# Attention rows of a graph network: one interleaved broadcast transfer per group and four buffers, in place of two transfers and two buffers

**Trace summary.** The page is one execution under the profiler, slowest core; times in us unless marked ns, Lnnn a source line. Parts: engine busy times, 40 slices in busy tenths (PEclk is TensorE's granted clock), DMA queues, the critical chain, the costliest instruction groups (busy, mean ns, idle before and its releaser), DMA issues.

```text
span 6209.3 us, 124760 instructions
## 1 busy us (share of the span) xinstructions
PE 4434.2 (71%) x26532; PEld 3536.9 (57%) x26536; DVE 3649.8 (59%) x10995; ACT 1762.8 (28%) x5600; POOL 3799.6 (61%) x3352
## 2 busy tenths in 40 slices
PE   3444437999928989987677777777736777777774
PEld 2444437999918888887455555555523434444432
DVE  5555576555574444445655555555546666667675
ACT  0000000000001111111466566566623444444442
POOL 4666778720007777776488888888835555555550
PEclk6555555555555555555888888889869999999996
DMA  5777644532204332232144444444434343434340
GB/s 118 166 167 164 172 117 140 164 105 74 66 23 119 78 77 77 77 77 65 17 36 36 36 36 35 35 36 36 36 68 130 107 109 107 108 107 108 106 108 17
DMA packets 418009, 536.36 MB, mean 86 GB/s; under 512 B 87248, under 2 KB 317210, under 8 KB 417933
## 3 DMA queue, kind: packets, MB, share of 16 engines
q0 software_dynamic: 213152, 301.19, 25.6%
q10 hardware_dynamic: 71712, 108.82, 7.5%
q1 hardware_dynamic: 133069, 125.61, 6.6%
HBM read 408.30 MB, written 126.99 MB: 86 GB/s over the span
## 4 chain that ended last, share of the span: by engine, by line
PE 30%; DMA 18%; POOL 16%; issue 14%; DVE 8%; ACT 6%; ACTq 6%; SPq 1%; DVEq 0%; POOLq 0%
POOL ACCB L443 11%; DMA acc_dram<-GR,ARENA 11%; PE WIDE L596 8%; PE WIDE L766 8%; DMA ACCB<-rows_dram 6%; ACT ACCB L794 5%; POOL acc_dram L452 4%; ACTq L319 4%; PE WIDE L598 3%; PE WIDE L707 2%; PE WIDE L532 2%; PE WIDE L689 2%; DVE T L980 1%; PE WIDE L634 1%; ACTq L794 1%
## 5 line engine op out<-in xcount | busy, mean ns | idle before, releaser
L452 POOL DMA_INDIRECT acc_dram<-GR,ARENA x830 | 1284.2, 1547 | 351.4 <-ACT GR L794 221.1
L469 POOL DMA_INDIRECT ARENA<-p_dram,SRCI x830 | 795.6, 959 | 630.3 <-DVE ARENA L1487 378.8
L435 POOL DMA_INDIRECT GR<-h_dram,SRCI x830 | 885.7, 1067 | 354.1 <-issue 236.0
L443 POOL DMA_INDIRECT ACCB<-h_dram,SRCI x830 | 807.8, 973 | 276.3 <-issue 251.9
L707 PEld LDWEIGHTS WIDE<-ACCB 128*128 128x128 f32 x3320 | 546.1, 221 | 391.6 <-issue 283.1
L707 PE MATMUL WIDE<-ACCB 128*128 128x128 f32 x3320 | 598.1, 310 | 235.1 <-issue 235.1
L766 PE MATMUL WIDE<-ARENA 128*128 128x256 f32 x1660 | 576.3, 429 | 258.8 <-ACT ACCB L794 245.7
L634 PE MATMUL WIDE<-ACCB 128*128 128x128 f32 x1660 | 648.7, 495 | 123.8 <-DMA ACCB<-h_dram,SRCI 90.3
L980 DVE TENSOR_TENSOR ACCB<-iota,DLC 128x640 f32<-128x640 f32 x332 | 275.1, 829 | 697.9 <-PE WIDE L636 380.6
L1396 DVE SCALAR_TENSOR_TENSOR ACCB<-WIDE,ARENA,ACCB 128x128 f32<-128x128 f32 x1660 | 568.5, 351 | 190.7 <-ACT ACCB L892 161.6
L596 PE MATMUL WIDE<-ACCB 128*128 128x128 f32 x1660 | 642.6, 491 | 33.6 <-DVE ACCB L980 33.6
(11 more groups left out here) (313 smaller groups left out, 8080.0 us busy)
## 6 DMA issues: line engine op xcount, KB each, us to landing
ACCB<-rows_dram ACTq DMA_DIRECT2D x332, 160.0 KB
g_dram<-GR SPq DMA_DIRECT2D x166, 320.0 KB
ACCB<-g_dram ACTq DMA_DIRECT2D x166, 320.0 KB, 3.0
ARENA<-rows_dram SPq DMA_DIRECT2D x166, 160.0 KB, 3.0
GR<-h_dram,SRCI POOLq DMA_INDIRECT x830
ACCB<-h_dram,SRCI POOLq DMA_INDIRECT x830, 2.5
acc_dram<-GR,ARENA POOLq DMA_INDIRECT x830
GR<-in_attr SPq DMA_DIRECT2D x830, 16.0 KB
```

What stands on the lines that cost most here:

```text
L435: pool.indirect_dma_start(GR[:, q, :], None, h_dram[:, :], row_of(j)).then_inc(landed[q], 16)
L443: pool.indirect_dma_start(GX[:, q, :], None, h_dram[:, :], row_of(j)).then_inc(l1_landed[q], 16)
L452: pool.indirect_dma_start(acc_dram[q % NACC][:, :], bass.IndirectOffsetOnAxis(ap=SCI[:, j:j + 1], axis=0), GR[:, q, :], None, compute_op=A ...
L469: pool.indirect_dma_start(HC3[:, j % RING3, :], None, p_dram[:, :], bass.IndirectOffsetOnAxis(ap=SRCI[:, j:j + 1], axis=0)).then_inc(lande ...
```

**Starting point.**

| | us |
|---|---|
| median of 3 runs (6211.16 to 6219.73) | 6213.37 |
| the profiled execution | 6211.11 |
| its span | 6209.3 |
| attention stage (93 to 852 us of the span) | 759 |
| softmax part (852 to 965) | 113 |
| message stage (965 to 1715) | 750 |

**Task.**

```python
h = (x @ W).reshape(n, H, C)                 # 4 heads of 32
a_src = (h * att_src).sum(-1)
a_dst = (h * att_dst).sum(-1)
alpha = a_src[src] + a_dst[dst]              # per edge and head
alpha = jnp.where(alpha >= 0, alpha, 0.2 * alpha)
m = jax.ops.segment_max(alpha, dst, num_segments=n)
ex = jnp.exp(alpha - m[dst])
...
out = jax.ops.segment_sum(h[src] * alpha[..., None], dst, num_segments=n)
```

**Change tried.** The two tables become one, `pairs_dram`, in which each slot has 128 numbers of the first row and then 128 of the second. The third table, which another layer uses, gets a name of its own. One transfer of 320 KB brings both rows of a group. `BCAST` has four buffers (`ABUFS`) in another part of SBUF (`T12`). ScalarE issues rows three groups ahead: those of groups 0 to 2 before its loop, and in the loop those of group g+3 in front of the copy of group g. VectorE's and ScalarE's loops hold four groups in place of two; the order of one-hots and picks on VectorE is the same. The compares read 128 of each 256 elements. One transfer is surplus (group 166, past the last group) and VectorE waits for it at the end, as the buffers' memory is used again.

```diff
--- before.py
+++ after.py
@@ -34,11 +34,12 @@
 assert ITER * RING == SLOTS
 
 
+ABUFS = 4
 GROUP = HALF
 GROUPS = SLOTS // GROUP
 LONG = 4
 LRING = LONG * GROUP
-assert GROUPS * GROUP == SLOTS
+assert GROUPS * GROUP == SLOTS and GROUPS % ABUFS == 2
 
 
 RING3 = 3 * RING
@@ -86,7 +87,8 @@
 
 
         h_dram = nc.dram_tensor("h_dram", (NPAD, D), F32, kind="Internal").ap()
-        rows_dram = [nc.dram_tensor(f"rows_dram{k}", (SPAD * P,), F16 if k == 2 else BF16, kind="Internal").ap() for k in range(3)]
+        pairs_dram = nc.dram_tensor("pairs_dram", (SPAD * 2 * P,), BF16, kind="Internal").ap()
+        src_rows_dram = nc.dram_tensor("src_rows_dram", (SPAD * P,), F16, kind="Internal").ap()
         g_dram = nc.dram_tensor("g_dram", (P, SLOTS, D), F32, kind="Internal").ap()
         p_dram = nc.dram_tensor("p_dram", (NPAD, ROW3), F32, kind="Internal").ap()
         slot_dram = [nc.dram_tensor(f"slot_dram{k}", (SPAD, 1), I32, kind="Internal").ap() for k in range(3)]
@@ -125,7 +127,7 @@
         ROWB = carve(T12[:, SPAD * 5:SPAD * 6].bitcast(BF16), 0, 2, SG, P)
         ROWH = carve(T12[:, SPAD * 6:SPAD * 6 + SPAD // 2].bitcast(F16), 0, SG, P)
         spread = ACCB[:, 0:6 * HALF * P].bitcast(BF16)
-        BCAST = carve(spread, 0, 2, 2, HALF * P)
+        BCAST = carve(T12[:, 0:ABUFS * HALF * P].bitcast(BF16), 0, ABUFS, HALF, 2, P)
         OTLO = carve(spread, 4 * HALF * P, 2, HALF, P)
         OTDST = carve(spread, 6 * HALF * P, 2, HALF, P)
         HIA = carve(spread, 8 * HALF * P, 2, HALF, NT)
@@ -353,8 +355,10 @@
             sp.wait_ge(stage_done, STAGE["att_made"])
             store_nodes(h_dram, H[:, :, :]).then_inc(ev("h0_stored"), 16)
             sp.wait_ge(stage_done, STAGE["rows_made"])
-            for k, rows in enumerate((ROWB[:, 0], ROWB[:, 1], ROWH)):
-                sp.dma_start(rows_dram[k].rearrange("(g p l) -> p g l", p=P, l=P), rows).then_inc(ev("rows_stored"), 16)
+            pairs = pairs_dram.rearrange("(g p k l) -> p g k l", p=P, k=2, l=P)
+            for k in range(2):
+                sp.dma_start(pairs[:, :, k, :], ROWB[:, k]).then_inc(ev("rows_stored"), 16)
+            sp.dma_start(src_rows_dram.rearrange("(g p l) -> p g l", p=P, l=P), ROWH).then_inc(ev("rows_stored"), 16)
             sp.wait_ge(ev("rows_stored"), 48)
             with sp.Fori(0, ITER) as i:
                 for h in range(2):
@@ -372,7 +376,7 @@
             with sp.Fori(0, ITER) as i:
                 for h in range(2):
                     sp.wait_ge(ev("l1_repeats"), i * RING + (h + 1) * HALF)
-                    sp.dma_start(SRCROWS[:, h, :], rows_dram[2][bass.ds((i * RING + h * HALF) * P, HALF * P)].partition_broadcast(P)
+                    sp.dma_start(SRCROWS[:, h, :], src_rows_dram[bass.ds((i * RING + h * HALF) * P, HALF * P)].partition_broadcast(P)
                                  ).then_inc(ev(f"l1_rows_landed{h}"), 16)
             sp.wait_ge(ev("scatters_done"), 1)
 
@@ -524,7 +528,7 @@
                 ts = tile_registers(ENG.PE, i)
                 for h in range(2):
                     n = i * 2 + h + 1
-                    pe.wait_ge(ev("a_onehot"), n + 2)
+                    pe.wait_ge(ev("a_onehot"), n + ABUFS)
                     pe.wait_ge(ev("a_picked"), n)
                     pe.wait_ge(ev("a_adas_copied"), n)
                     for k in range(HALF):
@@ -811,28 +815,28 @@
             act.wait_ge(ev("rows_stored"), 48)
             act.wait_ge(stage_done, STAGE["a_zeros"])
 
-            def a_rows(i, h):
-
-                act.wait_ge(ev("a_onehot"), i * 2 + h + 1)
-                for k in range(2):
-                    act.dma_start(BCAST[:, h, k, :], rows_dram[k][bass.ds((i * RING + h * HALF) * P, HALF * P)].partition_broadcast(P)
-                                  ).then_inc(ev(f"a_rows_landed{h}"), 16)
-
-            def a_adas(i, h):
-
-                act.wait_ge(ev("a_values"), i * 2 + h + 1)
-                copy(ADAS[:, bass.ds(i * RING + h * HALF, HALF), :],
-                     bank(2 + h)[:, 0:HALF * 8].rearrange("p (k c) -> p k c", c=8)).then_inc(ev("a_adas_copied"), 1)
-
-            a_rows(0, 0)
-            with act.Fori(0, ITER - 1) as i:
-                a_rows(i, 1)
-                a_adas(i, 0)
-                a_rows(i + 1, 0)
-                a_adas(i, 1)
-            a_rows(ITER - 1, 1)
-            a_adas(ITER - 1, 0)
-            a_adas(ITER - 1, 1)
+            def a_rows(i, b):
+
+                act.wait_ge(ev("a_onehot"), i * ABUFS + b + 1)
+                act.dma_start(BCAST[:, b].rearrange("p k c e -> p (k c e)"),
+                              pairs_dram[bass.ds((i * ABUFS + b) * HALF * 2 * P, HALF * 2 * P)].partition_broadcast(P)
+                              ).then_inc(ev(f"a_rows_landed{b}"), 16)
+
+            def a_adas(i, b):
+
+                act.wait_ge(ev("a_values"), i * ABUFS + b + 1)
+                copy(ADAS[:, bass.ds((i * ABUFS + b) * HALF, HALF), :],
+                     bank(2 + b % 2)[:, 0:HALF * 8].rearrange("p (k c) -> p k c", c=8)).then_inc(ev("a_adas_copied"), 1)
+
+            for b in range(ABUFS - 1):
+                a_rows(0, b)
+            with act.Fori(0, GROUPS // ABUFS) as i:
+                for b in range(ABUFS):
+                    ahead = b + ABUFS - 1
+                    a_rows(i + ahead // ABUFS, ahead % ABUFS)
+                    a_adas(i, b)
+            for b in range(GROUPS % ABUFS):
+                a_adas(GROUPS // ABUFS, b)
 
             act.wait_ge(stage_done, STAGE["ex_argument"])
             act.activation(EXF[:, :, 0:HEADS], ADAS[:, :, 0:HEADS], ACT.Exp).then_inc(ev("ex"), 1)
@@ -1126,39 +1130,40 @@
             made("a_zeros")
             v.wait_ge(ev("column_copied"), 5)
             link(ts1(SRC[:, :], SRC[:, :], -float(NPAD // 2), ALU.add))
-            v.sem_inc(ev("a_onehot"), 2)
+            v.sem_inc(ev("a_onehot"), ABUFS)
             v.sem_inc(ev("a_picked"), 2)
 
-            def a_onehot(i, h):
-
-                n = i * 2 + h + 1
-                v.wait_ge(ev(f"a_rows_landed{h}"), i * 32 + 32)
-                v.wait_ge(ev("a_picked"), n)
-                ts1(OTDST[:, h, :, :].rearrange("p k e -> p (k e)"), BCAST[:, h, 0, :], pcol[:, 0:1], ALU.is_equal)
-                ts1(OTLO[:, h, :, :].rearrange("p k e -> p (k e)"), BCAST[:, h, 1, :], pcol[:, 0:1], ALU.is_equal)
+            def a_onehot(i, b):
+
+                h = b % 2
+                v.wait_ge(ev(f"a_rows_landed{b}"), i * 16 + 16)
+                v.wait_ge(ev("a_picked"), i * ABUFS + b + 1)
+                ts1(OTDST[:, h, :, :], BCAST[:, b, :, 0, :], pcol[:, 0:1], ALU.is_equal)
+                ts1(OTLO[:, h, :, :], BCAST[:, b, :, 1, :], pcol[:, 0:1], ALU.is_equal)
                 tt(HIA[:, h, :, :], iotab[:, 0:NT].unsqueeze(1).broadcast_to([P, HALF, NT]),
-                   HIC[:, bass.ds(i * RING + h * HALF, HALF)].unsqueeze(2).broadcast_to([P, HALF, NT]),
+                   HIC[:, bass.ds((i * ABUFS + b) * HALF, HALF)].unsqueeze(2).broadcast_to([P, HALF, NT]),
                    ALU.is_equal).then_inc(ev("a_onehot"), 1)
 
-            def a_pick(i, h):
-
-                v.wait_ge(ev("a_values"), i * 2 + h + 1)
+            def a_pick(i, b):
+
+                h, n = b % 2, i * ABUFS + b
+                v.wait_ge(ev("a_values"), n + 1)
                 tt(PICK, bank(h)[:, 0:HALF * NT * HEADS].rearrange("p (k t c) -> p k t c", k=HALF, c=HEADS),
                    HIA[:, h, :, :].unsqueeze(3).broadcast_to([P, HALF, NT, HEADS]), ALU.mult).then_inc(ev("a_masked"), 1)
-                v.wait_ge(ev("a_masked"), i * 2 + h + 1)
-                v.tensor_reduce(AS[:, bass.ds(i * RING + h * HALF, HALF), :], PICK.rearrange("p k t c -> p k c t"),
+                v.wait_ge(ev("a_masked"), n + 1)
+                v.tensor_reduce(AS[:, bass.ds(n * HALF, HALF), :], PICK.rearrange("p k t c -> p k c t"),
                                 AX_X, ALU.add).then_inc(ev("a_picked"), 1)
 
             a_onehot(0, 0)
-            with v.Fori(0, ITER - 1) as i:
-                a_onehot(i, 1)
-                a_pick(i, 0)
-                a_onehot(i + 1, 0)
-                a_pick(i, 1)
-            a_onehot(ITER - 1, 1)
-            a_pick(ITER - 1, 0)
+            with v.Fori(0, GROUPS // ABUFS) as i:
+                for b in range(ABUFS):
+                    a_onehot(i + (b + 1) // ABUFS, (b + 1) % ABUFS)
+                    a_pick(i, b)
+            a_onehot(GROUPS // ABUFS, 1)
+            a_pick(GROUPS // ABUFS, 0)
             v.wait_ge(ev("a_picked"), 2 * ITER + 1)
-            a_pick(ITER - 1, 1)
+            a_pick(GROUPS // ABUFS, 1)
+            v.wait_ge(ev("a_rows_landed2"), (GROUPS // ABUFS + 1) * 16)
             v.wait_ge(ev("a_picked"), 2 * ITER + 2)
             v.wait_ge(ev("a_adas_copied"), 2 * ITER + 2)
             made("edge_values")
```

**Outcome.** Faster: a run takes 2.7% less time than it did.

The changed kernel takes 6048.3 us (median of 4 runs, 6045.5 to 6051.7); the kernel before, timed beside it, 6216.6 (6211.2 to 6221.7). The ratio is 0.9733, 95% interval 0.9721 to 0.9745: 168 us gone, where 167 were forecast. The profiled execution took 6048.2 us, its span is 6046.4.

What follows compares the result with a forecast made beforehand. The prediction took waits for rows to bind the attention stage at 4.548 us a group, then TensorE with its register load at 3.535: 165 steps save 167 us, from 6213 to 6046 us, range 5985 to 6095.

Steps and rivals of the forecast that it cites:

- What bounds, and the lap: Attention stage: a chain of waits binds; a lap of 8.56 us, 4.07 of it rows' flight, is worth two groups.
- TensorE with its register load late next: Attention stage: TensorE loads ten tile numbers every pair, issuing no matmul meanwhile; 7.07 us a pair, 3.535 us a group.
- longer loads: TensorE's register loads in the attention stage: some exceed the two usual kinds, so 0.07 us a pair was added.
- the compare's price: VectorE's one-hot compares with strided reads: taken at 0.39 us as before, with 0.82 us as upper bound.
- The lap of 2.81 us: VectorE's own pace in the old kernel, one-hots to one-hots where rows landed early, 0.04 us idle; taken per group.
- Rival 1: VectorE becomes the bound through compares of 0.82 us each: 3.67 us a group, 6068 us in all; chance 0.08.
- Transfers: Rows of the attention stage: flight 4.1 to 5.5 us, allowing 2.4 us a group with four buffers, no longer the limit.
- the two totals for the DMA share: Attention stage at 3.5 us a group: 0.81 with the rows' old cost, 0.65 at the cost of 2560-byte runs.
- Rival 3: Transfers stay the bound, deciding from a flight of 9.7 us on; at 11 us, 6102 us in all; chance 0.07.
- Rival 2: TensorE is quicker than priced: 5927 us with VectorE binding, or 5985 us with loads all short; chance 0.07.
- Rival 5: GpSimd's gathers fall behind beside a denser VectorE: 1840 us for 830, next stage 220 us late, 6433 us; chance 0.02.
- What would show it: Attention stage: last matmul near 682 us, VectorE's and TensorE's waits nearly gone, starts 2.4 and 4.0 or 5.3 apart, compares 0.39 us.

**Why the prediction was right.**

*What bounds, and the lap.* Right. The wait for rows went from 308.6 to 4.5 us, and four buffers alone give 144 of the 168 us.

*TensorE with its register load late next.* Right, and shown by taking the load away (92 us gone) and by taking VectorE's work away (nothing). The pair was priced at 2.37 + (3.96 + 5.29) / 2 + 0.07 and measured 2.33 + (3.98 + 5.50) / 2: both 7.07. Inside, the terms moved: the first step is 0.04 shorter, the long one 0.21 longer, and that the sum agrees to 0.01 is luck. The 0.07 us that I added for "longer loads" was near the size of a thing that I had not understood: the lengthening beside transfers, 0.09 us a load (1.74 to 1.83). With two transfers for each group, as four buffers alone have them, it was 0.38 a load, and the forecast would have been some 22 us short. Nor did all loads lie under the wait for rows in the old kernel: in 34 of its 83 pairs, too, the first matmul followed the load's end by 0.36 or 0.37 us.

*VectorE.* The step that failed is the compare's price. I took 0.39 us because operation, type and count are the same; it is 0.54 (first the group of compares with its busy time and mean, then ns min/median/max):

```profile
L988 DVE TENSOR_SCALAR ACCB<-T,pcol 128x640 bf16<-128x640 bf16 x332 | 165.7, 541 | 10.4 <-DMA T<-pairs_dram 4.5
...
L988 DVE TENSOR_SCALAR ACCB<-T,pcol x332: 534/542/548, 94.7 to 677.4; 128x640 bf16<-128x640 bf16 x166
```

So VectorE needs 3.01 us a group (476.23 to 479.24 in the timeline above) and not 2.81. In the short pair TensorE's 6.31 us stood against 6.02, a margin of 0.29 us and not the 0.71 that I claimed. It cost nothing only because TensorE with its load was longer still. The lap of 2.81 us was no bare one either: its second compare took 0.51 us and not 0.39. With contiguous compares and four buffers VectorE's undisturbed laps took 2.68 us, and twice 0.155 more gives the 3.0.

The Trainium skill, VectorE: DVE Perf Modes, § What auto-detection actually checks, had the size: by its condition 5 source rows against one destination run miss the two-port modes. My estimate by it, +0.17 us, stands beside the measured +0.155 in the median; no run here tells that condition from the stride of the read itself. With both tables in one run the compare of 1280 elements takes 0.55 us in the median, about what 640 strided ones take. Rival 1 had this mechanism, with a price three times too high.

*Transfers.* Flight taken at 4.1 to 5.5 us, measured 3.8, below that but above the lower bound of 3.0. Of the two totals for the DMA share, 0.81 and 0.65, the second came true: longer runs take less of the engines' time. Rival 3 falls, as VectorE doesn't wait for rows even with twice the bytes.

*Rival 2.* Its condition "loads all short" is no whim of the chip but the place of the start: met on purpose, it gave 5981 and 6007 us against the 5985 written.

*Rival 5.* The gathers took as long each as before beside a denser VectorE:

```profile
L439 POOL DMA_INDIRECT GR<-h_dram,SRCI x432: 942/947/1132, 92.8 to 689.8; - x144
```

They end at 1303 us, and the message stage ends at 1532. The cover of some 230 us was real, and the price of its loss is of the order of the rival's 220: 306 us when the gathers were held back. (By the rival's own 1840 us from 88 us on, the gathers would end at 1928 and be 234 us late; its 1914 goes with 2.2 us each.)

On the lock of a shared port (the Trainium skill, SBUF — State Buffer, § Who interferes with whom) the traces do show something, on VectorE's side. Before, the compares took from 0.37 to 0.63 us: of the 82 during which a gather's instruction ended on GpSimd 38 were over 0.06 us longer than the shortest, mean 0.45, and of the other 250 only 3, mean 0.38. The strided compares of the changed kernel lie between 0.53 and 0.55, with gathers and (in the run that holds them back) without. That fits the page's rule, with the contiguous compares in a two-port mode and the strided ones out of it; no run tested it.

*What would show it.* Last matmul near 682: 680.4. Starts 2.4 and 4.0 or 5.3 apart: 2.33, 3.98, 5.50. Not met: the compares were to stay at 0.39 us, and TensorE's wait for VectorE should have vanished from the list, while the rows still put 214 us down to VectorE, as the view knows no register loads.

*The rest.* The stages behind start 169 us earlier, and the medians are 168 us apart. In the profiled pair of spans (6209.3 and 6046.4) 163 of it is left, as the last layer took some 5 us longer in the changed kernel's; the profiled execution of the kernel before, 6211.1 us, lies 5 us under the median taken beside the changed kernel.

**What to carry to other kernels.**

When a wait is about to go, price what is late next by starts of instructions in laps where the old wait happened to be absent; a sequencer's register loads count in them, though neither busy time nor the list of waits shows them. Before giving VectorE less work, see whether it is late: the same compare was worth nothing in one kernel and 34 us in the next. Lay tables of loop values so that every load starts on a multiple of 16 bytes, and load more words less often.

**What the hardware showed beside this.**

- A load of ten words from SBUF into TensorE's registers took 1.08 us when its start was a multiple of 16 bytes from the table's start, and 2.40 us one or two words past one; 20 words on such multiples took from 1.36 us.
- The same loads lengthen with transfers beside them: means of 1.74 us at a DMA share of 0.32, 1.83 at 0.65, 2.11 at 0.74 (two transfers of 1280-byte runs), 2.21 at 0.78 (twice the bytes). The share alone doesn't order them: the kernel before had 1.82 at 0.70, also with two transfers of 1280-byte runs, and one transfer in such runs had 1.88 at 0.78. The Trainium skill, SBUF — State Buffer, § Who interferes with whom, says that DMA never contends with a compute engine. Its table lists data ports, and these runs show that a register load is another matter. By what it is held is open. Nearly all lengthened loads of the runs with four buffers ran beside a store out of SBUF (30 of 31 in the changed kernel, 11 of 12 with all starts on multiples of 16 bytes, 44 of 46 with two transfers, 48 of 54 with twice the bytes; 12 of 17 in the kernel before), but no run took the stores away and left the gathers.
- Executions of two kernels lay far further apart than the changed kernel's 6 us: 6043 to 6066 us with 1280-byte runs in one transfer, 5981 and 6007 with all loads short. In both the profiled one was the shortest; the longer ones have no trace, so that another meeting of loads and stores is behind it is only a guess.
